# Probability rows of a half of the heads cut in five chunks of 124, values placed by two queues

**Profiler page.** The page is one execution under the profiler, slowest core; times in us unless marked ns, Lnnn a source line. Parts: engine busy times, 40 slices in busy tenths (PEclk is TensorE's granted clock), DMA queues, the critical chain, the costliest instruction groups (busy, mean ns, idle before and its releaser), DMA issues.

```text
span 215.3 us, 4468 instructions; the slowest of 8 cores (211.2 to 215.3 us)
## 1 busy us (share of the span) xinstructions
PE 200.5 (93%) x1320; PEld 149.6 (69%) x1320; DVE 159.1 (74%) x248; ACT 124.9 (58%) x274; POOL 152.3 (71%) x135
## 2 busy tenths in 40 slices
PE   5559999979899999999999999999999999999884
PEld 5459858978888988989999858765454545545441
DVE  2599287798734949789797866979998987754841
ACT  0061515789728637778897978638445746346430
POOL 2398400797907588979888908496999999979550
PEclk9955699999999999999999999999999999999999
DMA  5999997138035081853500000000010101101021
GB/s 131 267 289 320 323 291 223 24 122 290 25 89 223 2 312 24 292 193 122 195 3 2 5 0 0 3 0 0 5 50 0 50 3 49 49 3 49 0 84 63
DMA packets 10781, 22.47 MB, mean 104 GB/s; under 512 B 2525, under 2 KB 3591, under 8 KB 10247
## 3 DMA queue, kind: packets, MB, share of 16 engines
q1 hardware_dynamic: 10759, 22.20, 32.3%
HBM read 19.91 MB, written 2.12 MB: 102 GB/s over the span
## 4 chain that ended last, share of the span: by engine, by line
PE 82%; DVE 5%; issue 4%; DMA 3%; ACT 2%; POOL 2%; SPq 1%; DVEq 0%; ACTq 0%; POOLq 0%
PE psum L971 13%; PE psum L990 10%; PE psum L919 10%; PE psum L909 5%; PE psum L874 4%; PE psum L877 4%; PE psum L881 3%; PE psum L969 3%; PE psum L1006 3%; PE psum L980 3%; PE psum L941 3%; PE psum L935 3%; PE psum L936 3%; DMA x_all<-x 3%; PE psum L950 2%
## 5 line engine op out<-in xcount | busy, mean ns | idle before, releaser
L327 POOL TENSOR_TENSOR hid<-hid,hmag 128x2048 f32<-128x2048 f32 x8 | 29.2, 3650 | 28.8 <-DVE hmag L674 28.8
L442 ACT ACTIVATE prob<-prob,nmx 128x77 f32<-128x77 f32 x128 | 34.7, 357 | 2.1 <-DVE nmx L634 2.1
L971 PE MATMUL psum<-wfc_t,xn 128*128 128x512 bf16 x128 | 32.8, 379 | 0.0
L492 ACT COPY prob<-psum 128x1024 bf16<-128x1024 bf16 x16 | 16.1, 1014 | 24.4 <-PE psum L980 24.4
L330 POOL TENSOR_TENSOR hq<-hid,hmag 128x2048 bf16<-128x2048 f32 x8 | 29.2, 3649 | 1.5 <-POOL hid L327 0.5
L990 PE MATMUL psum<-wpj_t,prob 128*128 128x512 bf16 x128 | 29.3, 379 | 0.0
L410 POOL TENSOR_TENSOR hq<-hid,hmag 128x512 bf16<-128x512 f32 x24 | 27.0, 1152 | 2.2 <-DVE hid L727 2.2
L919 PE MATMUL psum<-pairs 103*128 103x132 f32 x192 | 25.1, 279 | 1.1 <-DVE xn_lo L602 0.7
L919 PEld LDWEIGHTS psum<-pairs 103*128 103x128 f32 x192 | 23.0, 190 | 2.3 <-issue 1.9
L971 PEld LDWEIGHTS psum<-wfc_t,xn 128*128 128x128 bf16 x128 | 12.5, 98 | 13.8
L990 PEld LDWEIGHTS psum<-wpj_t,prob 128*128 128x128 bf16 x128 | 12.2, 98 | 14.0 <-issue 1.3
(11 more groups left out here) (112 smaller groups left out, 447.8 us busy)
## 6 DMA issues: line engine op xcount, KB each, us to landing
bias_in<-bias SPq DMA_DIRECT2D x8, 616.0 KB, 7.6
hid<-w_fc SPq DMA_DIRECT2D x4, 1024.0 KB, 11.1
hid<-w_proj SPq DMA_DIRECT2D x4, 1024.0 KB, 6.0
x_all<-x SPq DMA_DIRECT2D x8, 256.0 KB, 7.9
out<-x_all SPq DMA_DIRECT2D x8, 256.0 KB, 2.0
wfc_t<-wk SPq DMA_DIRECT2D x1, 1024.0 KB, 8.1
wpj_t<-wq SPq DMA_DIRECT2D x2, 512.0 KB, 10.3
wfc_t<-wv SPq DMA_DIRECT2D x1, 1024.0 KB, 13.5
```

Source lines behind the costliest of these rows:

```text
L327: nc.gpsimd.tensor_tensor(w, w, magic, ALU.add).then_inc(wchunk_sum, 1)
L442: last = nc.scalar.activation(part, part, ACT.Exp, bias=nmx[:, t % 2, h:h + 1])
L492: nc.scalar.copy(hq_t[:, t % 2, hf * (FC // 2):(hf + 1) * (FC // 2), :].rearrange("p a b -> p (a b)"), bank[T4_BANK + hf].bitcast(BF16)).t ...
L971: last = nc.tensor.matmul(bank[k], xq_t[:, t % 2, c, :], wfc_t[:, c, k * D:(k + 1) * D], start=False, stop=c == DC - 1)
```

**Timings so far.**

| what | us |
|---|---|
| median of 3 runs (218.0 to 218.65) | 218.47 |
| the profiled execution | 217.89 |
| its span, on the slowest core (cores 211.2 to 215.3) | 215.3 |
| TensorE matmul busy | 200.5 (93%) |
| VectorE busy | 159.1 (74%) |
| GpSimd busy | 152.3 (71%) |
| ScalarE busy | 124.9 (58%) |
| value products, L919: 192 matmuls of 103 x 132 | 25.1 |
| probability transposes, L909: 96 of 128 x 103 | 14.6 |
| copies to `prob_t`, L449: 32 of 103 x 384 | 14.6 |
| TensorE's share of the chain that ended last | 82% |

**Task.**

```python
qp, kp, vp = (layernorm(x) @ wq.T) * 32 ** -0.5, ctx @ wk.T, ctx @ wv.T     # 16 heads of 32
attn = softmax(einsum('bnhd,bmhd->bhnm', qp, kp) + bias)                    # 77 keys a head
x = x + einsum('bhnm,bmhd->bnhd', attn, vp).reshape(B, N, C) @ proj_w.T + proj_b
h = gelu(block_quant(layernorm(x)) @ block_quant(w_fc).T + b_fc)            # 2,048 hidden
x = x + block_quant(h) @ block_quant(w_proj).T + b_proj
```

**Patch.** The eight heads of a half are now one row of 616 probabilities, cut in five chunks of 124 (the last starts four early). Chunks 0 and 1 are transposed, copied and multiplied where the first group of the half was, chunks 2 to 4 where the second was. A chunk touches two or three heads, and its product writes only their columns: 66 or 99 in place of 132. So a tile has 10 transposes in place of 12, and 20 matmul records of products in place of 24; the copies to `prob_t` have 256 and 384 columns in turn in place of 384 each. `v_rows` and `vals` keep the two halves side by side, so one transfer places a run of keys for both; there are twelve, dealt in turn on SP and GpSimd. GpSimd waits for `v_rows` and issues its six ahead of the quantizing of the first weight chunk.

```diff
+    HK = HH * KEYS
-    NPT = -(-GK // P)
-    PR = -(-GK // NPT)
-    STARTS = [min(c * PR, GK - PR) for c in range(NPT)]
+    NPT = -(-HK // P)
+    PR = -(-HK // NPT)
+    STARTS = [min(c * PR, HK - PR) for c in range(NPT)]
+    PIECES = [[c for c in range(NPT) if (STARTS[c] + PR > GK) == bool(part)] for part in range(2)]
+    FIRST_HEAD = [STARTS[c] // KEYS for c in range(NPT)]
+    HEADS_IN = [(STARTS[c] + PR - 1) // KEYS - FIRST_HEAD[c] + 1 for c in range(NPT)]
+    HV = max(HEADS_IN)
...
-        pairs = sb("pairs", [P, G * NPT * (GV + P)], F32)
-        vals = pairs[:, 0:G * NPT * GV].rearrange("p (g c n) -> p g c n", g=G, c=NPT)
-        prob_t = pairs[:, G * NPT * GV:].rearrange("p (g n) -> p g n", g=G)
+        pairs = sb("pairs", [P, 2 * NPT * (HV * VD + P)], F32)
+        vals = pairs[:, 0:2 * NPT * HV * VD].rearrange("p (c h f v) -> p c h f v", c=NPT, h=HV, f=2)
+        prob_t = pairs[:, 2 * NPT * HV * VD:].rearrange("p (f c n) -> p f c n", f=2, c=NPT)
...
-        v_rows = sb("v_rows", [P, HEADS, VD], F32)
+        v_rows = sb("v_rows", [P, HH, 2, VD], F32)
...
-                for c, r, k, n, h in runs:
-                    src = v_rows[k:k + n].rearrange("k (g h) v -> k g h v", h=HG)[:, :, h, :]
-                    sp.dma_start(vals[r:r + n, :, c, h * VD:(h + 1) * VD], src).then_inc(vals_placed, 16)
+                for c, r, k, n, h, slot in runs[0::2]:
+                    sp.dma_start(vals[r:r + n, c, slot], v_rows[k:k + n, h]).then_inc(vals_placed, 16)
...
+            def place_values():
+                pool.wait_ge(v_rows_ready, 1)
+                for c, r, k, n, h, slot in runs[1::2]:
+                    nc.gpsimd.dma_start(vals[r:r + n, c, slot], v_rows[k:k + n, h]).then_inc(vals_placed_pool, 16)
...
             rstd1(3)
+            place_values()
             quantize_weights(0)
...
-                nc.scalar.copy(prob_t[0:PR, g, :], bank[TP_BANKS[g % 2]][0:PR, 0:NPT * P]).then_inc(prob_t_ready, 1)
+                pieces = PIECES[g % 2]
+                nc.scalar.copy(prob_t[0:PR, g // 2, pieces[0]:pieces[-1] + 1, :].rearrange("p c n -> p (c n)"),
+                               bank[TP_BANKS[g % 2]][0:PR, 0:len(pieces) * P]).then_inc(prob_t_ready, 1)
...
-                for c in range(NPT):
-                    first = g * GK + STARTS[c]
-                    last = nc.tensor.transpose(bank[TP_BANKS[g % 2]][0:PR, c * P:(c + 1) * P],
+                for i, c in enumerate(PIECES[g % 2]):
+                    first = g // 2 * HK + STARTS[c]
+                    last = nc.tensor.transpose(bank[TP_BANKS[g % 2]][0:PR, i * P:(i + 1) * P],
                                                prob[:, t % 2, first:first + PR], ident[:])
...
-                dst = bank[AV_BANK + g // 2][:, g % 2 * GV:(g % 2 + 1) * GV]
-                for c in range(NPT):
-                    last = nc.tensor.matmul(dst, prob_t[0:PR, g, c * P:(c + 1) * P], vals[0:PR, g, c, :],
-                                            start=c == 0, stop=c == NPT - 1)
+                for c in PIECES[g % 2]:
+                    heads = slice(FIRST_HEAD[c] * VD, (FIRST_HEAD[c] + HEADS_IN[c]) * VD)
+                    last = nc.tensor.matmul(bank[AV_BANK + g // 2][:, heads], prob_t[0:PR, g // 2, c, :],
+                                            vals[0:PR, c, 0:HEADS_IN[c], g // 2, :],
+                                            start=c == 0, stop=c == NPT - 1, skip_group_check=True)
...
-                    pe.wait_ge(vals_placed, 16 * len(runs))
+                    pe.wait_ge(vals_placed, 16 * len(runs[0::2]))
+                    pe.wait_ge(vals_placed_pool, 16 * len(runs[1::2]))
```

More of the change, by code:

```diff
@@ L46, in xattn_ffn @@
     GK = HG * KEYS
+    HH = HEADS // 2
     SC = HEADS * KEYS
-    HH = HEADS // 2
-    NPT = -(-GK // P)
-    PR = -(-GK // NPT)
-    STARTS = [min(c * PR, GK - PR) for c in range(NPT)]
+    HK = HH * KEYS
[3 more added lines that the diff above has]
+    PIECES = [[c for c in range(NPT) if (STARTS[c] + PR > GK) == bool(part)] for part in range(2)]
     VD = HD + 1
     GV = HG * VD
+    FIRST_HEAD = [STARTS[c] // KEYS for c in range(NPT)]
+    HEADS_IN = [(STARTS[c] + PR - 1) // KEYS - FIRST_HEAD[c] + 1 for c in range(NPT)]
+    HV = max(HEADS_IN)
     TILES = S // P
@@ L177, in xattn_ffn @@
         bias_loaded = [sem(f"bias_loaded{i}") for i in range(2)]
-        vals_placed = sem("vals_placed")
+        vals_placed, vals_placed_pool = sem("vals_placed"), sem("vals_placed_pool")
         wq_hi_ready, wq_lo_ready = sem("wq_hi_ready"), sem("wq_lo_ready")
@@ L227, in xattn_ffn @@
                 n = min(KEYS - k, STARTS[c] + PR - i)
-                runs.append((c, i - STARTS[c], k, n, h))
+                runs.append((c, i - STARTS[c], k, n, h, h - FIRST_HEAD[c]))
                 i += n
@@ L514, in _ @@
             act.wait_ge(v_done, 1)
-            nc.scalar.copy(v_rows[0:KEYS, :, 0:HD], bank[V_BANK][0:KEYS, :].rearrange("k (h d) -> k h d", h=HEADS)
+            nc.scalar.copy(v_rows[0:KEYS, :, :, 0:HD], bank[V_BANK][0:KEYS, :].rearrange("k (f h d) -> k h f d", f=2, h=HH)
                            ).then_inc(v_rows_ready, 1)
```

**After the run.** Change in run time: -1.7%.

The changed kernel takes 214.37 us (214.06 to 214.81, 4 runs) against 218.24 us before (217.2 to 218.65, 4 runs): ratio 0.9831, 95% interval 0.9806 to 0.9857. That is 3.87 us less.

What follows compares the result with a forecast made beforehand. The prediction took TensorE to bound the attention tiles: 0.57 us of products plus 0.22 us of transposes saved, 0.79 us a tile, 6.3 us over eight, reduced for waits to about 4.4 us, giving 214.1 us, range 211.8 to 216.9.

Steps and rivals of the forecast that it cites:

- The direction: Whole kernel: faster by over 0.3% at chance 0.87, within 0.3% at 0.06, slower at 0.07.
- The price of a narrower product: Value products in the attention tiles: 0.107 us each at 66 or 99 columns, against 0.113 us at 132.
- The work taken out: TensorE per attention tile: 0.57 us less of value products and 0.22 us less of probability transposes, together 0.79 us.
- The wait for ScalarE's copies: Attention tiles: fewer instructions cover ScalarE's copies, so the fourth transpose group may wait 0.1 to 0.2 us a tile.
- What the other engines take back: Eight attention tiles: waits and busy VectorE and ScalarE cut the saving from 6.3 us to about 4.4 us.
- The waits of the first tile: First attention tile: full of waits for other engines, a reason to take some off the saving; no separate size.
- the stand before VectorE's residual: Third attention tile: stands until VectorE's residual at 84 us, a reason to take some off the saving; no separate size.
- The placement: Value transfers before the first product at 44.9 us: six on GpSimd beside six on SP land earlier and cost nothing.
- the strongest way to slower: GpSimd transfers take over 2 us each to prepare, delaying weight quantizing and first product some 5 us; about 220 us.

**Why the prediction was right.**

The forecast was 214.1 us, and 214.37 us was measured. The direction, the cause and the price of an instruction were right. Of the 4.4 us that were forecast only 2.96 us arrived within the span; 0.75 us outside of it, which was not foreseen, made up for half of the difference. That the forecast came within 0.3 us is in that part luck.

**The main cause is the number of f32 products and transposes in the attention tiles, each with a load of its own.** A tile has 20 product records in place of 24 and 10 transposes in place of 12. A kernel with the new chunks but products still 132 columns wide kept 2.61 of the 2.96 us that the change gained between the copy of the value rows and the end; a kernel with the old chunks and 66 columns instead of 132 gained 0.63 us there, with a ratio of 0.9984 (0.9962 to 1.0007). The new chunks also shortened ScalarE's copies, 14.6 us busy to 13.4, and no run tells the two apart; in the fifth and sixth tile, where no plain wait of TensorE shows, its own work and one stall of 0.15 us account for the gain.

**The price of a narrower product: right.** The prediction said that half the columns would hardly pay, since f32 key products of 77 columns took 0.214 us each at half the granted clock, which is 0.107 us at the full clock. Measured 0.109 us a record (1.74 us for 16), and the kernel with narrow products alone shows the same floor, 1.96 us for 18 of 66 columns, where the columns in proportion would take 0.057 us each. The prediction's reason, that the load of the stationary operand does not shrink, was not tested by itself, since that operand had 128 columns in every kernel. It is not a floor of every record: sixteen bf16 transposes of 128 x 128 took 0.89 us, 0.056 us each, where an f32 one took 0.11. The Trainium skill, TensorE: Matmul & The Clock Gate, section LDWEIGHTS (loading the stationary operand), gives columns / 1.2 ns for a load, which is 107 ns for 128 columns. The narrow f32 records agree with it at the full clock, 0.109 us each. The Trainium skill, TensorE: Matmul & The Clock Gate, section Weight-path perf modes, says that the fast load is not used for FP32. The 0.056 us of the bf16 transposes beside 0.109 us fits that.

**The work taken out: right.** 0.79 us a tile was forecast; by the chain it is 24 x 0.113 - 20 x 0.109 = 0.53 us of products and 2 x 0.11 = 0.22 us of transposes, 0.75 us.

**The wait for ScalarE's copies: right.** It was put at 0.1 to 0.2 us a tile. In the fifth tile five transposes took 0.71 us instead of 0.55, and the fifth and sixth tile became 0.61 and 0.62 us shorter, which is 0.75 less 0.15 us to within 0.02.

**What the other engines take back: too low, and this is the term that was mis-sized.** Of 6.3 us over eight tiles the prediction took off 1.9 and let 4.4 arrive. In the span 2.96 of the 6.0 us taken out arrived, 0.31, 0.23, 0.54, -0.13, 0.61, 0.62, 0.12 and 0.65 us by tile, so the other engines took back 3.0. The prediction called VectorE and ScalarE over 80% busy; ScalarE was 79 and 86% busy in its two windows. The waits of the first tile and the stand before VectorE's residual (called the third tile's there, the fourth's in this cut, from one set of output transposes to the next) had been named, the other weak places not. In the second tile TensorE now waits 1.0 us for ScalarE's copy of the probabilities, which stands behind exponentials, where it waited 0.55 us for the exponentials before; in the fourth it resumes after a wait of 0.7 us for VectorE's residual, 0.2 before; in the seventh it waits 0.5 us for the rows that GpSimd quantizes, a wait that was absent before. With the middle chunk of each half left out altogether, which took another 5.2 us of work from TensorE, only 2.30 us arrived, and the wait for GpSimd grew to 1.0 us.

**Time outside the span: not in the prediction.** 0.75 us of the gain lies between a run's time and the span of its slowest core, 2.4 us before and 1.65 after. All kernels with chunks of 124 had 1.5 to 1.7 us there and those with chunks of 103 had 2.3 to 2.5 (medians). It is not the GpSimd queue (2.45 us with it in the old kernel, 1.65 without it in the new), not the number of TensorE's records (1.56 us with 96 more) and not the number of DMA packets (10,220 in the old kernel with the GpSimd queue and 10,217 in the new one without). What it is stays open; the size of the value and probability buffer and the order of the code also differ, and were not tried. The remaining 0.16 us is less than what the moment at which the cores start moves a median.

**The placement: right.** It should cost nothing, and on the queues it costs nothing: a GpSimd issue took 0.54 us (median), the transfers landed 2.0 to 5.8 us after their issue (medians of the cores), before the first product, and the weight quantizing behind them still waited 1.4 us for VectorE, as the last bracket of this line shows:

```profile
39.42 3.65 POOL L337 TENSOR_TENSOR hid<-hid,hmag 128x2048 f32<-128x2048 f32 x1 [1.42 <-DVE hmag L687]
```

So the strongest way to slower, over 2 us a transfer, did not happen. It brings little either: with all twelve on SP the kernel took 214.67 us, the first product waited 1.0 to 1.6 us for them on most cores, and by the median the tile ended no later; only on the core with the longest wait did the first two tiles take 0.5 us more. The old kernel with its six transfers on both queues took 218.67 us against 218.48.

**What to carry to other kernels.**

Where small f32 products of 66 to 132 columns each have a stationary operand of their own, count the products, not their columns: cut the contraction into as few pieces as 128 partitions allow, even across the groups in which the work was thought of, and look for a row of the same profile with few columns to see the floor. Then go through the tiles one by one for the wait that comes next; a full engine in a window of 20 us says little on how much of a saving arrives, here half of it. And compare two traces between landmarks in the work and not from the start of the span, where the cores differ by 4 to 5 us. When a run built as a control gets slower, look at what its added instructions bring with them: here it was a packet of instructions in the way of the last store.

**What the runs showed of the hardware.**

A record of 66 f32 columns cost 0.109 us, of 132 columns 0.113 to 0.115: halving the columns gained 4 to 6 ns. The transfers within the chip's buffer issued by GpSimd took that engine 0.54 us each, less than SP's 0.72 (medians of core 0), and landed in 2.0 us there and in up to 5.8 us on the core that came to them first. Forty-eight small transposes behind the last product lengthened the last part by 1.5 us, though the last result was added before they ended: they brought a twelfth 16 KB packet of instructions, and the last store, whose end came after that packet, landed in 3.0 to 3.8 us in place of 2.0. And the time outside the span, 2.4 us in one family of kernels and 1.65 in another, did not follow anything that was varied.
